# An attention and feed-forward layer on eight cores: VectorE's small steps in two-tensor forms, first constants issued by ScalarE, and a new order of all stages

**Trace summary.** How to read it: one execution, slowest core, us unless ns; L and a number is a source line. 1 busy time by engine, 2 the same in 40 slices (tenths; PEclk the granted TensorE clock), 3 DMA queues, 4 the chain that set the end, 5 groups by cost and what they waited for, 6 DMA issues and landing times.

```text
span 240.5 us, 3861 instructions; the slowest of 8 cores (236.9 to 240.5 us)
## 1 busy us (share of the span) xinstructions
PE 180.3 (75%) x1147; PEld 82.6 (34%) x1162; DVE 186.6 (78%) x467; ACT 196.3 (82%) x222; POOL 149.6 (62%) x130
## 2 busy tenths in 40 slices
PE   8727628598778887788778677897759779985982
PEld 3306304244333332232333214222225232742671
DVE  2589999999976678977999888889776765248825
ACT  2949848589897898998989999999887999993552
POOL 8892451998498759896351549971794269684011
PEclk9985976989988999999999955999997999998597
DMA  5850525242005100000000000000000000000101
GB/s 105 220 12 5 129 59 149 94 124 78 33 24 139 37 0 3 0 0 3 2 0 3 3 0 1 3 0 0 3 0 3 0 3 0 3 1 0 44 0 48
DMA packets 6086, 7.99 MB, mean 33 GB/s; under 512 B 810, under 2 KB 5106, under 8 KB 5778
## 3 DMA queue, kind: packets, MB, share of 16 engines
q1 hardware_dynamic: 6066, 7.73, 12.8%
HBM read 5.56 MB, written 2.10 MB: 32 GB/s over the span
## 4 chain that ended last, share of the span: by engine, by line
DVE 42%; PE 29%; ACT 13%; issue 7%; POOL 7%; DMA 1%; DVEq 0%; POOLq 0%; ACTq 0%
DVE mx L1248 12%; PE psO L751 9%; PE psS L738 5%; PE psM L800 4%; DVE Rt L1133 4%; POOL Rt L548 3%; DVE Ut L1126 3%; DVE early L1126 3%; ACT Pt L914 3%; ACT Rt L922 2%; PE psM L720 2%; DVE xn L1108 2%; PE psM L769 2%; ACT Rt L926 2%; DMA x<-x 1%
## 5 line engine op out<-in xcount | busy, mean ns | idle before, releaser
L1248 DVE TENSOR_REDUCE mx<-psM 128x1 f32<-128x512 f32 (+3 forms) x96 | 59.4, 653 | 10.5 <-PE psM L804 5.5
L914 ACT ACTIVATE Pt<-psS 128x1024 f32<-128x1024 f32 (+2 forms) x60 | 54.2, 936 | 8.7 <-PE psS L741 6.6
L800 PE MATMUL psM<-KA,QA 128*128 128x512 bf16 (+3 forms) x114 | 35.0, 348 | 16.9 <-DVE mx L1248 6.6
L504 POOL TENSOR_TENSOR Rt<-Rt,Ut 128x2048 f32<-128x2048 f32 (+1 forms) x6 | 22.9, 3814 | 26.3 <-ACT Rt L926 26.3
L738 PE MATMUL psS<-QA,KA 128*128 128x512 bf16 (+3 forms) x138 | 35.9, 339 | 3.5 <-ACT Pt L914 2.4
L548 POOL TENSOR_TENSOR Rt<-Rt,mB 128x2048 f32<-128x2048 f32 (+3 forms) x10 | 33.5, 3348 | 7.2 <-ACT Rt L949 3.4
L751 PE MATMUL psO<-Pt,V 128*32 128x512 f32 (+3 forms) x288 | 30.3, 517 | 0.9 <-ACT Pt L914 0.5
L541 POOL TENSOR_SCALAR Rt<-Rt,rcv 128x512 f32<-128x512 f32 (+3 forms) x40 | 24.6, 616 | 9.4 <-ACT Rt L930 6.7
L800 PEld LDWEIGHTS psM<-KA,QA 128*128 128x128 bf16 x120 | 10.9, 100 | 44.0 <-DVE mx L1248 20.2
L504 POOL TENSOR_TENSOR Rt<-Rt,early 128x1536 f32<-128x1536 f32 (+2 forms) x6 | 18.6, 3094 | 8.5 <-ACT Rt L926 8.5
L738 PEld LDWEIGHTS psS<-QA,KA 128*128 128x128 bf16 x144 | 13.1, 101 | 21.8 <-issue 10.8
(11 more groups left out here) (168 smaller groups left out, 357.2 us busy)
## 6 DMA issues: line engine op xcount, KB each, us to landing
QA<-q_parts SPq DMA_DIRECT2D x6, 192.0 KB
KA<-k_parts SPq DMA_DIRECT2D x6, 192.0 KB
q_parts<-sp SPq DMA_DIRECT2D x2, 384.0 KB, 3.7
k_parts<-sp SPq DMA_DIRECT2D x2, 384.0 KB, 4.2
QA<-q_parts SPq DMA_DIRECT2D x6, 96.0 KB
KA<-k_parts SPq DMA_DIRECT2D x6, 96.0 KB
x<-x SPq DMA_DIRECT2D x2, 256.0 KB, 5.1
w_sb<-w SPq DMA_DIRECT2D x2, 256.0 KB, 7.1
```

Of the source, the lines that this page charges most:

```text
L504: engine.tensor_tensor(tile(k), tile(k), Ut[k % 2][:, :, 0:span(k)[1]], ALU.add).then_inc(pass_done_by, 1)
L800: last = nc.tensor.matmul(o[:, s - s0, :], queries(s, P * tb, P), KA[:, kh, s, 0:kn], start=s == s0, stop=not diag, skip_group_check=True)
L914: nc.scalar.activation(Pt[:, n % PR, hr[0]:hr[1], 0:w], scores_of(i, hr[1] - hr[0], w), ACT.Exp).then_inc(s_free[i % 2], 1)
L1248: nc.vector.tensor_reduce(mx[:, kh, i0:i0 + ns, tb], misc(u)[:, 0:ns * kn].rearrange("p (s k) -> p s k", s=ns), AX.X, ALU.max if s0 < N_ST ...
```

**Starting point.**

| | before |
|---|---|
| median of 3 runs | 242.72 us (241.61 to 242.74) |
| the profiled execution | 242.32 us, span 240.5 us on its slowest core |
| spans of the 8 cores | 236.9 to 240.5 us |
| VectorE busy | 186.6 us (78%) |
| ScalarE busy | 196.3 us (82%) |
| TensorE matmul busy | 180.3 us (75%) |
| GpSimd busy | 149.6 us (62%) |
| chain of waits, by engine | VectorE 42%, TensorE 29%, ScalarE 13%, issue 7%, GpSimd 7% |

**Reference program.**

```python
x = x + layernorm(attn(layernorm(x)))      # qkv, rotary, three kinds of head, projection
x = x + layernorm(ffn(x))                  # W1, W2 quantized to -1, 0, 1; relu between

# plain heads: causal softmax(q k / sqrt(8)) v
# hyperbolic heads:
tq, tk = sqrt(1/curv + sum(q*q)), sqrt(1/curv + sum(k*k))
inner = q @ k.T - tq * tk.T
dis = sqrt(1/curv) * arccosh(maximum(-curv * inner, 1 + 1e-7))
out = softmax(1 / (1e-6 + dis) + causal) @ v
# normalised heads: causal softmax(sqrt(8) * (q/|q|) (k/|k|)) v
```

**Modification.** The order list is replaced as a whole. Some small VectorE steps that were written with one tensor and constants (or with a bf16 operand) take forms in which both operands are fp32 tensors; splitting a maximum into parts gets steps that read the bf16 part back into fp32 first (two more in `m_split`, two more in `mth`). The three first constants are issued from ScalarE's queue, with `kc` first. In `CHOICE` the root's addition of tile 11 goes from GpSimd to VectorE, the shift of tile 9 from VectorE to GpSimd, the shift of tile 11 from GpSimd to VectorE, and one reciprocal deviation from ScalarE to GpSimd. Two new kinds of choice (`rotary`, `part`) exist; only two `part` steps use the other engine, GpSimd. `warm` shares the memory of `yn`.

```diff
 CHOICE = {
-    "rstd": [1, 0, 0, 0, 1, 0, 1, 0, 1, 1, 1, 1, 0, 1],
+    "rstd": [1, 0, 0, 0, 0, 0, 1, 0, 1, 1, 1, 1, 0, 1],
-    "add_root": [0, 0, 0, 0, 0, 0, 0, 0, 0, 0, 0, 0],
+    "add_root": [0, 0, 0, 0, 0, 0, 0, 0, 0, 0, 0, 1],
-    "shift": [0, 0, 0, 0, 0, 1, 0, 0, 0, 1, 0, 0],
+    "shift": [0, 0, 0, 0, 0, 1, 0, 0, 0, 0, 0, 1],
+    "rotary": [0, 0, 0, 0, 0, 0, 0, 0],
+    "part": [0, 1, 1, 0],
...
         @block.sync
             e.dma_start(x2[:, 0:HB, :], tokens(x, 0, HB)).then_inc(x_in[0], 16)
-            for dst, src in ((cv[:, :], curv.partition_broadcast(P)), (wq_sb[:, :], wqkv), (kc[:, :], consts[:, 0:KCW])):
-                e.dma_start(dst, src).then_inc(first_in, 16)
...
         @block.scalar
+            for dst, src in ((kc[:, :], consts[:, 0:KCW]), (wq_sb[:, :], wqkv), (cv[:, :], curv.partition_broadcast(P))):
+                e.dma_start(dst, src).then_inc(first_in, 16)
             e.preload_act_table_set("natural_log_exp_and_others")
...
             def norm_apply(x, m, src, dst):
-                    nc.vector.tensor_scalar(dst(n), src(n), mv[x][:, n, 0:1], rstd[x][:, n:n + 1],
-                                            ALU.subtract, ALU.mult).then_inc(ln_out[x], 1)
+                    nc.vector.scalar_tensor_tensor(dst(n), src(n), mv[x][:, n, 0:1], rstd[x][:, n:n + 1].broadcast_to([P, C]),
+                                                   ALU.subtract, ALU.mult).then_inc(ln_out[x], 1)
...
                 if what == "n_power":
-                    nc.vector.tensor_scalar(n4[:, :, 0, 0:N_NORM], n4[:, :, 0, 0:N_NORM], NORM_MIN2, 1.0 / HD, ALU.max, ALU.mult)
-                    nc.vector.tensor_scalar(n4[:, :, 1, 0:N_NORM], n4[:, :, 1, 0:N_NORM], NORM_MIN2, None, ALU.max)
+                    for s in range(2):
+                        heads = n4[:, :, s, 0:N_NORM]
+                        nc.vector.scalar_tensor_tensor(heads, heads, NORM_MIN2, nscale[:, s:s + 1].unsqueeze(2)
+                                                       .broadcast_to([P, HB, N_NORM]), ALU.max, ALU.mult)
...
                 if what == "hm_u":
-                    nc.vector.tensor_scalar(hm[:, c, 1], hm[:, c, 0], ARG_MIN, None, ALU.max).then_inc(hm_step, 1)
+                    nc.vector.scalar_tensor_tensor(hm[:, c, 1], hm[:, c, 0], ARG_MIN, hm[:, c, 0], ALU.max, ALU.max).then_inc(hm_step, 1)
...
                 if what == "mth":
-                    nc.vector.tensor_copy(parts[0], hm[:, c, 3]).then_inc(hm_part, 1)
-                    nc.vector.tensor_tensor(hm[:, c, 4], hm[:, c, 3], parts[0], ALU.subtract).then_inc(hm_part, 1)
-                    nc.vector.tensor_copy(parts[1], hm[:, c, 4]).then_inc(hm_part, 1)
-                    nc.vector.tensor_tensor(parts[2], hm[:, c, 4], parts[1], ALU.subtract).then_inc(hsp_ready, 1)
+                    nc.vector.tensor_reduce(parts[0], same(whole), AX.X, ALU.max).then_inc(hm_part, 1)
+                    nc.vector.tensor_reduce(part_h, same(parts[0]), AX.X, ALU.max).then_inc(hm_part, 1)
+                    nc.vector.scalar_tensor_tensor(rest_h, whole, 1.0, part_h, ALU.mult, ALU.subtract).then_inc(hm_part, 1)
+                    nc.vector.tensor_reduce(parts[1], same(rest_h), AX.X, ALU.max).then_inc(hm_part, 1)
+                    nc.vector.tensor_reduce(part_h, same(parts[1]), AX.X, ALU.max).then_inc(hm_part, 1)
+                    nc.vector.scalar_tensor_tensor(parts[2], rest_h, 1.0, part_h, ALU.mult, ALU.subtract).then_inc(hsp_ready, 1)
...
                 if what == "m_split":
                     nc.vector.tensor_reduce(parts[0], both, AX.X, ALU.max, negate=True).then_inc(m_step[i], 1)
-                    nc.vector.scalar_tensor_tensor(mres[:, h, t], mm[:, h, t], -1.0, parts[0], ALU.mult,
+                    nc.vector.tensor_reduce(mpart[:, h, t], same(parts[0]), AX.X, ALU.max).then_inc(m_step[i], 1)
+                    nc.vector.scalar_tensor_tensor(mres[:, h, t], mm[:, h, t], -1.0, mpart[:, h, t], ALU.mult,
                                                    ALU.subtract).then_inc(m_step[i], 1)
                     nc.vector.tensor_reduce(parts[1], ...).then_inc(m_step[i], 1)
-                    nc.vector.tensor_tensor(parts[2], mres[:, h, t], parts[1], ALU.subtract).then_inc(msp_ready[i], 1)
+                    nc.vector.tensor_reduce(mpart[:, h, t], same(parts[1]), AX.X, ALU.max).then_inc(m_step[i], 1)
+                    nc.vector.scalar_tensor_tensor(parts[2], mres[:, h, t], 1.0, mpart[:, h, t], ALU.mult,
+                                                   ALU.subtract).then_inc(msp_ready[i], 1)
```

The last lines of the order list, before and after (the 16 lines above them differ as well):

```diff
-h_root fill h_exp h_cosh fill pv fill h_exp h_cosh h_lnd f2 ot h_inv h_pv pv*2 oev h_pv hv oev_h h_lnd fill*2 h_inv
-ot_h ot pv*2 oev yT proj h_exp h_pv oev_h ot h_exp ot_h oev h_pv hv oev_h yT c_mid ot_h ot yT cT c_norm c_out proj*2
-f1 c_mid f1 c_mid cT c_norm*2 cT f1 f2 f1 f2 c_out f2 c_out*2
+h_pv oev h_inv oev_h h_lnd fill ot_h fill ot pv h_inv yT oev proj pv h_exp h_pv oev_h ot oev ot_h h_exp h_pv oev_h
+yT hv c_mid ot ot_h yT cT c_norm proj*2 c_mid*2 f1*2 c_norm cT*2 c_norm f1 c_out f2 f1 f2 hv c_out f2 c_out*2
```

More of the change, by code:

```diff
@@ L180 @@
 ORDER = """
[L181 to L195, removed]
@@ L196 @@
-h_root max0*2 h_cosh max0 fill max0 m_split0 fill mts0 h_exp h_pv fill hs h_cosh pv hs fill proj pv*2 h_ln fill*3
-oev h_pv pv h_lnd c_mid fill*2 hs fill c_norm h_ln h_root hv h_inv pv cT fill f1*2 h_lnd f1 fill pv h_inv fill f1
-h_root fill h_exp h_cosh fill pv fill h_exp h_cosh h_lnd f2 ot h_inv h_pv pv*2 oev h_pv hv oev_h h_lnd fill*2 h_inv
-ot_h ot pv*2 oev yT proj h_exp h_pv oev_h ot h_exp ot_h oev h_pv hv oev_h yT c_mid ot_h ot yT cT c_norm c_out proj*2
-f1 c_mid f1 c_mid cT c_norm*2 cT f1 f2 f1 f2 c_out f2 c_out*2
+qpad a_stats qpad kpad qpad xT fills a_norm kpad qpad*2 busy qpad curv qpad kpad qkv*4 hp a_stats qpad busy n_power
@@ new lines @@
+n_scale busy square busy*2 kpad n_heads busy hv n_root a_norm n_term busy hx split busy split xT ht w_abs part*2 ht
+busy ht qkv*2 ht qkv*2 hs busy*2 square hs busy load hs n_power hs hx n_root w_tot n_scale hp h_ln n_heads h_root
+w_tern n_term busy max_h split busy*2 max_h hv hs load split max_h busy*2 max_h hs max_h busy hs busy part max_h
+part h_cosh busy max1 fill hs fill busy*2 load h_lnd hs*2 max1 ht max_h h_ln max1 busy max1 hv max_h*2 h_root ht
+max1 fill max_h*2 h_ln ht hm_u ht busy hm_root hs hm_dist max1 hv fill h_ln hm_split max_h pv fill h_root*2 pv fill
@@ new lines @@
+m_split1 mth h_cosh*2 mts1 mb max_h mb pv max0 h_inv max0 fill max_h pv oev fill max_h max0 mb fill mb h_lnd max0
+h_lnd fill max0 pv max_h*2 fill max_h pv h_inv max_h*2 fill max1 h_cosh h_exp pv max_h*2 fill hv hs h_inv max_h pv
+ot fill hs h_exp hs h_pv h_lnd h_inv oev fill hs load max_h pv fill h_pv hs*2 fill h_ln fill max0 h_root hs max_h pv
+hs fill pv h_ln max0 max_h*2 h_exp max1 max0*2 ot h_root h_exp max0 fill max1 fill max0 max1 hv h_pv hs max0 h_cosh
+hs fill hs m_split0 fill max_h h_cosh h_lnd pv mts0 hs max_h*2 fill max_h pv hv max_h*3 hs fill h_pv hs h_ln fill
@@ new lines @@
+max0 pv max_h pv hs max_h h_root pv fill hs fill max1 oev h_lnd max_h fill max1 max_h hm_u fill hm_root max1*2 pv
+h_ln hm_dist max1*2 fill max1 hm_split h_root max0 fill h_inv max1 pv mth max0 mb*2 pv max1*2 mb pv oev_h mb h_cosh
+h_lnd max0*2 hv m_split1 h_cosh max0*2 mts1 max0 ot h_inv ot_h h_inv h_exp max0 fill h_exp fill hs h_pv max0 fill
+max0 hv max0 fill oev h_lnd hs h_pv max0 pv hs fill hs h_inv fill*2 hs pv max0*2 h_ln h_exp max0 ot fill hs fill
+hs*2 h_root h_ln h_root pv max0*2 fill max0 pv h_pv max0*4 fill h_cosh max0*3 pv fill m_split0 mts0 h_exp yT hs
@@ L201 @@
+fill*2 h_cosh pv hs pv proj h_ln pv oev fill*3 pv c_mid h_lnd fill hs fill h_inv fill h_pv h_root h_lnd pv c_norm
+fill cT f1*2 h_ln h_inv fill*2 f1 pv fill hv h_exp f1 h_root pv h_cosh h_exp fill h_cosh fill h_lnd f2 pv ot h_pv pv
+h_pv oev h_inv oev_h h_lnd fill ot_h fill ot pv h_inv yT oev proj pv h_exp h_pv oev_h ot oev ot_h h_exp h_pv oev_h
+yT hv c_mid ot ot_h yT cT c_norm proj*2 c_mid*2 f1*2 c_norm cT*2 c_norm f1 c_out f2 f1 f2 hv c_out f2 c_out*2
 """
@@ L229 @@
 PLACES = {"rstd": ("pool", "scalar"), "square": ("pool", "vector", "scalar"), "add_root": ("pool", "vector"),
-          "distance": ("pool", "vector", "scalar"), "shift": ("pool", "vector"), "ht": ("scalar", "vector")}
+          "distance": ("pool", "vector", "scalar"), "shift": ("pool", "vector"), "ht": ("scalar", "vector"),
+          "rotary": ("vector", "pool"), "part": ("vector", "pool")}
 WHERE = {what: [PLACES[what][v] for v in where] for what, where in CHOICE.items()}
@@ L318, in build @@
         half = sb("half", [P, N_HYP])
+        nscale = sb("nscale", [P, 2])
         xadd = sb("xadd", [P, 2, N_HYP])
@@ L322, in build @@
         unused = sb("unused", [P, NSTEP * N_HYP])
-        warm = sb("warm", [P, HALF], BF16)
         mhalf = sb("mhalf", [P, HB])
@@ L352, in build @@
         mres = sb("mres", [P, N_STD, NB])
+        mpart = sb("mpart", [P, N_STD, NB])
```

(98 more changed lines are left out.)

**After the run.** Slower: a run takes 7.7% more time than it did.

The kernel after takes 261.61 us (median of 4 runs, 259.42 to 263.61), against 242.58 us for the kernel before (4 runs, 241.61 to 242.74). The ratio is 1.0765, 95% interval 1.0689 to 1.0841: 7.7% slower, where 0.8% faster was forecast.

The account below looks back on a forecast made before the run. No engine was full; the chain of waits wound mostly between VectorE and TensorE. Savings 1.95 + 1.1 + 0.5 + 0.5 less 1.3 gave 2.75 us, about two thirds reaching the end, 1.9 us: 240.8 us, range 237.2 to 243.6.

Parts of the forecast that it names:

- The new forms are free of the wait behind GpSimd: Two 16-element VectorE steps on the chain, 1.13 and 1.28 us, lose their excess: 0.9 and 1.05 us, 1.95 together.
- The new order: no row prices it, I leave it at nothing.: Replaced order list: could give as much again as the forecast gain or take it; counted as nothing.
- Added steps: 2.6 us of VectorE, half on the chain.: Eight steps in plain and four in hyperbolic splits of maxima, 0.22 us each; 1.3 us of cost on the chain.
- Norm steps from 335 to 292 ns: Layer norm steps on VectorE may get shorter, saving 0.5 us for the dozen on the path at the end.
- An earlier `kc` gives 0.5 us.: At the start the weight load waited 1.32 us on the last constant; issuing `kc` earlier saves perhaps 0.5 us.
- The last tile's shift and addition: Last tile's shift, 1.25 us on GpSimd, takes 0.69 us on VectorE; with the root's equal-sized addition, 1.1 us saved.
- The strongest way to a slower kernel: 244.8 us.: New order makes an in-order engine stand, added steps delay matmuls: two 1.3 us waits plus the added steps' other half.

**Why the prediction was wrong.**

**The main cause of the measured outcome.** VectorE stood inside its own instructions for 14.2 us behind GpSimd passes, against 3.4 us before. In the kernel after, core 6: 2.83, 2.43 and 0.57 us for subtractions of 8 or 16 elements that take 0.17 to 0.18 us alone, 1.52 for a clamp of 0.17, 5.38 for four norm steps of 1.14, 5.61 for a shift of 2.28. In the kernel before: 1.12, 1.27 and 0.53 for steps of 0.17 to 0.23, and 3.38 for the same shift (and 1.42 for its first four norm steps instead of 1.14). The difference is 10.8 us, and VectorE's busy time grew by 11 us: the added steps (2.1 us) and the work that moved to GpSimd (1.8 us less) nearly cancel. With the subtractions of the plain split, the clamp and the norm written so that they read one tensor from SBUF, in the same order, the kernel took 244.2 to 246.0 us beside 244.1 for the kernel before. Here the cause is shown, by taking it away, and not only argued.

**"The new forms are free of the wait behind GpSimd", 1.95 us.** This step failed. The excess was rightly read as a wait for GpSimd. But nothing in the profile said that an instruction with two fp32 operands escapes it, and one row spoke against it: the 1.28 us step in the kernel before was already a two-tensor form. The clamp, whose form did change, went from 1.12 to 1.52 us. In the kernel after, the split's step (16 elements) took 2.43 us, and its like of 8 elements, 0.17 us before, took 2.83 us. With the old forms put back in the new order, the two split steps took 2.65 and 2.99 us in the same places. The Trainium skill, "SBUF — State Buffer", section "Who interferes with whom", says that a VectorE instruction with two SBUF inputs contends with a GpSimd instruction that reads SBUF, that `tensor_scalar` from SBUF to SBUF can contend too, that a `tensor_reduce` never does on this chip, and that the one issued first keeps the other out until it is done. The traces agree in each: held to 2.83 us in the two-tensor form, four norm steps held to 5.40 us as `tensor_scalar` in the new order, 0.17 us for a `tensor_reduce` under the same pass as the 2.83. They also agree that a GpSimd instruction that only writes holds up the old norm form (2.02 us for four steps behind a memset) and not the new one (1.14 us). That last is the only gain of the new forms that a row shows.

**"The new order: no row prices it, I leave it at nothing."** This step failed too, and it was the largest. An order fixes which VectorE step meets which GpSimd pass. In the kernel after, one split of maxima starts 1.7 us into a 4.5 us pass, another 1.1 us into a 3.5 us pass, a norm step 0.24 us into a 4.7 us pass. With the order and choices of before and the new forms the kernel took 253.3 us, 1.04 times before; so about half of the loss came with them. With the new order and choices and the old forms it took 258.6 us, 1.06 times before: they make most of the loss without the forms. The order was never run without the choices, so how the two share it is open.

**"Added steps: 2.6 us of VectorE, half on the chain."** The size was near (12 steps of 0.17 us, 2.1 us); the step failed in what they set off. In the old order three added steps ahead of the first subtraction of a hyperbolic split delayed it until 0.01 us behind the start of a GpSimd pass of 2.35 us. It was held 2.2 us, TensorE idled 3.9 us, and between 55 and 81 us the kernel fell 5 us further behind.

**TensorE's clock was no term of the sum.** TensorE idled 4.00, 3.30, 3.19 and 4.81 us for held VectorE steps. During or just behind the last three the granted clock fell from 2.4 to 1.2 GHz; the first lay in a stretch at 1.2 GHz that had begun ahead of it, as one had in the kernel before. After 4.81 us of idle time, four matmuls of the feed-forward layer took 3.75 us, and with TensorE kept busy through the same wait 1.95 us. The stretch from 202 to 213 us had a mean granted clock of 0.54, while the kernel before was at 1.00 from 184 to 220 us. This is the likely reason why 8.5 us of waits, taken away by rewriting only the split and the clamp, gave 13 us. How much of the 19 us is clock is not settled: the run that kept TensorE busy gained 6 us, but a VectorE wait of 3.3 us went with it, and up to 5 us came from filler matmuls that started too late and stood ahead of the work.

**"Norm steps from 335 to 292 ns", 0.5 us.** Mis-sized: they take 338 to 345 ns where nothing holds them. The row for 292 ns was a `tensor_tensor`; a step with two operations costs as before.

**"An earlier `kc` gives 0.5 us."** Wrong in sign. TensorE waits for all three constants, and the last, the broadcast curvature, landed later: TensorE's first token work went from 7.97 to 8.52 us in the median of the cores. The token load landed later too (VectorE's first step at 4.25 us before, 5.03 after, medians of the cores). The loads are now issued side by side in the first microseconds; that this delays them was not tested by itself.

**"The last tile's shift and addition", 1.1 us.** Near in size: 0.84 us and 0.69 us on VectorE. No run tests it alone, and it could not show against 19 us.

**"The strongest way to a slower kernel: 244.8 us."** Right in kind in that an in-order engine stands and the matmuls that need the maxima come late. It counted two waits of 1.3 us; the trace has five of 1.35 to 4.24 us.

**What to carry to other kernels.**

Where VectorE and GpSimd both work from SBUF, look for VectorE instructions whose duration doesn't fit their size and lay GpSimd's timeline beside them: their length is the rest of a GpSimd pass, so it changes with every shift in time, and a schedule made from durations alone misses it. Small steps on the path to TensorE are best written as a `tensor_reduce` over operands laid side by side (0.17 to 0.23 us for 8 or 16 elements in every row here), or with an operand in PSUM (0.69 us for 512 elements in every row here). Rewrite the whole chain: where the clamp was rewritten and the multiplication behind it was not, the multiplication was held instead, 1.31 us for 0.18. Price a wait at its own length plus what TensorE loses at the lower clock behind it.

**What the runs showed of the hardware that was not expected.**

- An instruction on 8 elements a partition can take 2.99 us, and the profile calls it busy; it ends within 0.15 us of the end of the GpSimd pass.
- Which engine goes first can hang on 0.01 us: a VectorE subtraction that started at 67.35 us was held by a pass that started at 67.34.
- A held step can free or catch another one 5 us later: the shift of 2048 elements took 5.61 us in the kernel after and 2.28 us once the split ahead of it was not held, with no change to the shift. It also took 2.28 us with the split held, where filler matmuls had moved it behind the next GpSimd pass: its place against that pass decides.
- The wait goes the other way too: in the kernel with only the split and the clamp rewritten the shift ran from 146.22 us among GpSimd's four multiplications, and these took 4.94 us, against 2.99 us where nothing held them.
